# Attention weights summed in four strips of 32 columns, with VectorE adding the strips

### Which function is being tuned?

```python
q, k, v = heads(q), heads(k), heads(v)        # 16 heads of 64
q, k = _rope(q), _rope(k)
att = jnp.einsum('bhqd,bhkd->bhqk', q, k) * (1.0 / np.sqrt(D))
att = jnp.where(causal, att, -jnp.inf)
att = jax.nn.softmax(att, axis=-1)
y = jnp.einsum('bhqk,bhkd->bhqd', att, v)
y = y.transpose(0, 2, 1, 3).reshape(B, T, C)
return y @ w_proj + b_proj
```

### Which lines change?

The sums of a round's two steps are made together, after the values of both: four matmuls with 32 columns of ones, at columns 0, 32, 64 and 96 of bank B (head 0 even step, head 0 odd step, head 1 even step, head 1 odd step). A strip then holds the sum over every second key tile. After ScalarE has copied B to `den`, VectorE adds the two strips of each head into a new tile `dsum`, so that each half of the partitions has its head's sums again, and reciprocal and product use `dsum`. In the first query block, the odd strips have no columns below 128, and there the even strip is copied. The copy into `den` waits for the additions of the pair before, no longer for its product.

```diff
-        for half in range(2):
-            ins = e.matmul(c.pb["B"][64 * half:64 * half + 64, off:512], c.ones64,
+    for half in range(2):
+        for i in steps:
+            qm, cc, kt = STEPS[i]
+            off = max(0, (kt - 4 * qm) * 128)
+            pt = (i % PTS) * 1024
+            col = 64 * half + 32 * (kt % 2)
+            ins = e.matmul(c.pb["B"][col:col + 32, off:512], c.ones64[:, 0:32],
                            c.pt[:, pt + half * 512:pt + half * 512 + 512 - off],
-                           start=(kt == 0), stop=(kt == 4 * qm + 3), tile_position=(0, 64 * half),
+                           start=(kt < 2), stop=(kt >= 4 * qm + 2), tile_position=(0, col),
                            skip_group_check=True)
-        c.f.pv.up(ins)
+    c.f.pv.up(ins, 2)
...
     if pair > 0:
-        e.wait_ge(c.f.y.sem, pair)
+        e.wait_ge(c.f.dp.sem, 4 * pair)
     c.f.ds.up(e.copy(c.den, c.pb["B"][:, 0:512]))
...
+def dve_f_sums(c, e, pair):
+
+    e.wait_ge(c.f.ds.sem, pair + 1)
+    if pair > 0:
+        e.wait_ge(c.f.y.sem, pair)
+
+    n = 128 if pair < 8 else 0
+    for r in range(4):
+        a, b = 32 * r, 32 * (r ^ 1)
+        if n:
+            e.tensor_copy(c.dsum[a:a + 32, 0:n], c.den[32 * (r & 2):32 * (r & 2) + 32, 0:n])
+        c.f.dp.up(e.tensor_add(c.dsum[a:a + 32, n:512], c.den[a:a + 32, n:512], c.den[b:b + 32, n:512]))
+
+
 def dve_f_recip(c, e, pair, half):
-    e.wait_ge(c.f.ds.sem, pair + 1)
-    d = c.den[:, half * 256:(half + 1) * 256]
+    e.wait_ge(c.f.dp.sem, 4 * pair + 4)
+    d = c.dsum[:, half * 256:(half + 1) * 256]
     c.f.rd.up(e.reciprocal(d, d))
...
-    c.f.y.up(e.tensor_mul(ysl, ysl, c.den))
+    c.f.y.up(e.tensor_mul(ysl, ysl, c.dsum))
...
         if kt == 2 and pair > 0:
+            dve_f_sums(c, e, pair - 1)
             dve_f_recip(c, e, pair - 1, 0)
```

More of the change, by code:

```diff
@@ L1573, in tiles_f @@
     c.den = al("den", [128, 512], F32)
+    c.dsum = al("dsum", [128, 512], F32)
     c.wsm = al("wsm", [128, 4 * DM], BF16)
@@ L1610, in signals_f @@
         c.s[n] = nc.alloc_semaphore("f_" + n)
-    c.f = signals(nc, "f", "one u s pv exp af df mv ln rs nm t1 rope dx mix halo ka res yc ds rd y")
+    c.f = signals(nc, "f", "one u s pv exp af df mv ln rs nm t1 rope dx mix halo ka res yc ds dp rd y")
 def side_bank(c, it):
@@ L2121, in dve_f @@
     dve_f_copy(c, e, 8 * NMEGA - 1)
+    dve_f_sums(c, e, 8 * NMEGA - 1)
     dve_f_recip(c, e, 8 * NMEGA - 1, 0)
```

### What did one profiled run look like?

One profiled execution on the slowest core, in us unless ns is written; L12 is line 12 of the kernel. 1 busy time (PEld: TensorE's weight loads), 2 busy tenths in 40 slices (PEclk: granted clock), 3 DMA queues, 4 the chain that ended last, 5 costly groups with the idle time before them and its releaser, 6 DMA issues. The chain is left out here.

```text
span 4758.7 us, 71871 instructions; the slowest of 8 cores (4744.0 to 4758.7 us)
## 1 busy us (share of the span) xinstructions
PE 3784.6 (80%) x22122; PEld 1634.8 (34%) x22122; DVE 2060.9 (43%) x3591; ACT 2132.2 (45%) x2702; POOL 275.2 (6%) x363
## 2 busy tenths in 40 slices
PE   0321898988989889778887778898989899899996
PEld 0210444444444444333333223333333333333332
DVE  0540343333433334346664545656464433533324
ACT  0320342343423434212221234465767687787881
POOL 0000010000100001100000101100000000000000
PEclk9975999999989999879888889999999999999997
DMA  9568312222122221031123334463545434334334
GB/s 123 145 136 108 94 59 81 83 70 79 59 81 87 67 79 59 36 115 74 73 75 123 126 111 149 130 202 119 197 133 184 144 125 160 123 130 153 116 118 151
DMA packets 211623, 532.41 MB, mean 112 GB/s; under 512 B 61920, under 2 KB 77408, under 8 KB 199392
## 3 DMA queue, kind: packets, MB, share of 16 engines
q1 hardware_dynamic: 173072, 371.41, 23.4%
q0 software_dynamic: 19760, 80.90, 8.4%
q10 hardware_dynamic: 18432, 75.51, 5.0%
HBM read 462.86 MB, written 119.28 MB: 122 GB/s over the span
## 5 line engine op out<-in xcount | busy, mean ns | idle before, releaser
L1935 ACT ACTIVATE pt<-pEF,ebias 128x1024 bf16<-128x1024 f32 x576 | 616.5, 1070 | 603.4 <-PE pEF L1811 346.4
L1935 ACT ACTIVATE pt<-pCD,ebias 128x1024 bf16<-128x1024 f32 (+1 forms) x576 | 586.1, 1018 | 0.1
L731 PE MATMUL pA<-xnb,winm 128*128 128x512 bf16 x1152 | 310.3, 418 | 203.8 <-DMA winm<-winb_h 182.4
L1837 PE MATMUL pA<-pt,vb 128*64 128x512 bf16 (+3 forms) x2304 | 440.6, 381 | 5.6 <-DVE yraw L2085 2.3
L1843 PE MATMUL pB<-pt,ones 128*64 128x512 bf16 (+3 forms) x2304 | 423.6, 369 | 0.0
L1749 PE MATMUL pT<-xn,wsm 128*128 128x512 bf16 x1024 | 268.6, 398 | 57.1 <-DVE t L2010 51.6
L938 ACT ACTIVATE M<-pCD 128x1024 bf16<-128x1024 f32 x128 | 131.1, 1024 | 406.3 <-PE pCD L801 405.8
L1811 PE MATMUL pEF<-q,kb 64*128 64x512 bf16 (+1 forms) x1152 | 223.1, 383 | 57.8 <-DMA vb<-vh 45.3
L731 PE MATMUL pB<-xnb,winm 128*128 128x512 bf16 x1024 | 245.9, 383 | 0.2
L1811 PE MATMUL pCD<-q,kb 64*128 64x512 bf16 (+2 forms) x1152 | 213.0, 364 | 29.2 <-ACT pt L1935 25.4
L2091 DVE RECIPROCAL den<-den 128x256 f32<-128x256 f32 x128 | 220.1, 1735 | 30.2 <-ACT den L1922 30.0
(11 more groups left out here) (217 smaller groups left out, 6371.1 us busy)
## 6 DMA issues: line engine op xcount, KB each, us to landing
winm<-winb_h SPq DMA_DIRECT2D x272, 256.0 KB, 2.6
xa<-x SPq DMA_DIRECT2D x64, 512.0 KB, 5.8
wsm<-wqkb_h SPq DMA_DIRECT2D x128, 256.0 KB, 3.2
xb<-x SPq DMA_DIRECT2D x64, 512.0 KB, 7.9
wbg<-wpb_h SPq DMA_DIRECT2D x18, 1024.0 KB, 6.8
xtm<-x SPq DMA_DIRECT2D x32, 512.0 KB, 4.2
xrt<-x SPq DMA_DIRECT2D x32, 512.0 KB, 3.5
x<-xrt SPq DMA_DIRECT2D x32, 512.0 KB, 2.7
```

What stands on the lines that cost most here:

```text
L731: ins = e.matmul(bank[:, 0:512], c.winm[:, (i % 4) * DM + kc * 128:(i % 4) * DM + (kc + 1) * 128], c.xnb[:, kc * 512:(kc + 1) * 512], star ...
L1837: e.matmul(c.pb["A"][64 * half:64 * half + 64, off:512], c.vb[:, slot + kt * 128 + 64 * half:slot + kt * 128 + 64 * half + 64], c.pt[:, pt ...
L1935: c.f.exp.up(e.activation(out, banks, AF.Exp, bias=c.ebias[:, 1:2], scale=0.125))
```

### How fast was the old version?

| | before |
|---|---|
| median of 3 runs | 4769.33 us |
| profiled execution: time, span of the slowest core | 4760.23 us, 4758.7 us |
| TensorE matmul busy | 3784.6 us (80%) |
| VectorE busy | 2060.9 us (43%) |
| ScalarE busy | 2132.2 us (45%) |
| matmuls of values (L1837), sums (L1843) | 440.6 us, 423.6 us busy, 2304 each |
| exponentials (L1935, both banks) | 616.5 and 586.1 us busy, 576 each |

### What was expected?

TensorE was taken to set the pace in the attention stage. Gross gain 110 us, less 20 us for stalls on VectorE and about 20 us absorbed, net 70 us off 4765: 4695 us, range 4645 to 4775.

### What happened to the run time?

Slower: a run takes 2.3% more time than it did.

The change made the kernel slower: 1.0229 times the time before, 95% interval 1.0188 to 1.0271. The undisturbed runs took 4866.97 and 4880.14 us against 4759.49 to 4769.33 us before; in the others one die ran at a lower clock (median of all four 4941.31 us), and they are left out of the ratio. The forecast was 4695 us, from 4645 to 4775.

What follows compares the result with a forecast made beforehand.

Steps and rivals of the forecast that it cites:

- TensorE sets the pace, VectorE has room: In the attention stage from 2800 us TensorE is busy 87 to 95%, VectorE 29 to 55%, so shorter TensorE rounds help.
- The additions priced at 20 us: At pair ends, VectorE's four additions (2.8 us per pair, 177 us) delay side matmuls, mostly in early blocks: 20 us lost.
- The gain of 110 us gross: Per round, one pass fewer: 0.22 us in 448 full rounds (97 us), perhaps 13 us in 128 diagonal ones.
- The 20 us that I took for absorbed in late blocks: Late blocks, with 38 of 240 us of idle ScalarE, and next-pair loads absorb about 20 us of the gain.
- The rival that I named: On TensorE four strips run two by two: nothing saved, VectorE's additions stay, about 4795 us; no separate chance given.

### Why was the prediction wrong?

The main cause is VectorE's additions, 2.8 us at each of 64 pair ends: with the additions alone, and the matmuls of the sums left as they were, the kernel took 1.0233 times the time before (about 111 us more), the same as the whole change (1.0229). The strips without the additions took 0.994. TensorE's longer waits for VectorE are some 72 of the 110 us by which the eight query blocks grew with the additions alone; the rest fits TensorE's lower clock at the same places.

- **"TensorE sets the pace, VectorE has room": right on average, wrong at the pair ends.** VectorE was busy for 29 to 55% of the stretches, but just after a pair ends it has two reciprocals of 1.74 us and a product to make, and the operations that empty TensorE's two side banks stand behind them in the same queue. In one pair followed through the traces, the second of the seventh query block, TensorE already waited 1.03 us before. There nothing was left to hide more work: additions of 0, 0.69 and 2.83 us gave waits of 1.03, 1.78 and 3.78 us. Over the whole stage (mean of 8 cores) the waits that VectorE ended were 111.5 us before, 112.8 with the strips alone, 123.4 with one addition on all 128 partitions (0.69 us) in place of the four, 184.0 with the four additions alone and 190.4 with the change.

- **The additions priced at 20 us: the step that failed.** They cost about 111 us. Their length was right (four in 2.82 us, 170.5 us in all), but I counted stalls "mostly in the early blocks", and with the additions alone all eight blocks grew, the fifth to the seventh still by 12 to 14 us each. Of the 56 pairs from the second query block on, 33 made their first five rounds over 1 us longer with the change, 106 us in all (mean of 8 cores); the other 23 came out 4 us shorter together. What decides, as far as the traces show, is the side work on a pair's first rounds. In the second to the seventh block the second and third pair, with query and key projections that VectorE empties, lost 2.5 to 5.4 us each, 46 us in all. The first pair of these blocks and of the last lost 2.7 to 4.7 us each, 25 us in all: there the output projection waits for the product itself (2.3 to 5.4 us, where only the last of these blocks had such a wait before, 2.7 us). Pairs whose first rounds carry the feed-forward's gate projection alone, whose banks ScalarE empties, lost nothing.

- **The clock was left out.** In that same pair, with the change, the clock granted to TensorE fell to 0.50 at the end of its wait of 4.04 us, and the matmuls behind it took 0.6 us and not 0.39. Time weighted by the missing share of the clock (a microsecond at half clock counts as half of one), over the eight query blocks (mean of 8 cores), was 72 us before, 145 us with the change, 122 us with the additions alone, 96 us with the one addition of 0.69 us and 75 us with the strips alone. In the first five rounds of the pairs it rose from 64 to 133 us with the change, in all other rounds only from 8 to 12. So the additions bring the lower clock and the narrow strips alone do not, and it sits where TensorE stops; that the stops cause it is read from this place and order, no run separates the two. "TensorE: Matmul & The Clock Gate" in the Trainium skill, section "Why this matters for your kernels", warns of clock drops after idle gaps between bursts of matmuls. The trace agrees in that pair, with 0.50 behind the wait of 4.04 us.

- **The gain of 110 us gross: half of each round's saving was never there.** I took a removed pass for 0.22 us saved. The pass does cost 0.22 us (made twice, the second adds 0.22 us), but a fourth shape of matmul in the round adds a change from 64-column to 32-column strips, 0.11 us, so a round saves 0.10 us. Without the additions, about 29 us reached the end. The 20 us that I took for absorbed in late blocks were put in the wrong place: with the strips alone the last block gained most, 8.0 us, and the first three 1.3 us together. "TensorEngine Tiling (Array Packing)" in the Trainium skill, section "Key Properties", says that changing the tiling mode drains TensorE. The trace has a pause of 0.11 us at the change; that it is a drain no run shows.

- **The rival that I named did not come.** Strips running two by two would have left the sums about where the values are, which still run so, at 353.8 us busy; they took 230.7 us. Its time, 4795 us, was 30 us over the 4765 us of before, though it priced nothing but the additions, and these stood at 20 us. The time landed on the slower side by another way, the one term that I had judged small.

Left open: the two parts measured alone add up to about 1.7%, just under the interval of the whole change (1.88 to 2.71%). The longer time at the lower clock, 145 us against 122 us with the additions alone, fits that, but no run separates it.

### What carries over to other kernels?

Price work moved to another engine by what stands behind it in that engine's queue at that moment, not by its mean busy share: if the busiest engine already waits there, each added microsecond was passed on here, and a lowered clock added to it. An addition on a quarter of the partitions took as long as one on all of them, so four strip additions cost four full operations. A pass that a new tile shape makes superfluous saves its length less the change of shape: 0.22 us less 0.11 here.

### What did the runs show of the hardware?

Four strips of 128 rows by 32 columns, each with its own stream of 512 columns, run together: a second pass came at a cost of 0.22 us, the pace of two 64-column strips. A change from 64-column to 32-column strips costs some 0.11 us, where going from values to sums in another bank at the same width costs next to nothing (passes 0.21 to 0.24 us apart). On VectorE four f32 additions of 32x512, read across strips, took 2.82 us, about 0.70 us each, and one of 128x512 took 0.69 us. TensorE's time at a lower clock nearly all lay in the first five rounds after a pair's end (133 of 145 us with the change, 64 of 72 before), where it also waits for VectorE.
